# Front, score fold and fourth layer of a four-layer graph kernel rebuilt

## What was changed

The last adjacency tile of 74 rows is loaded in pieces of 64 and 10 rows. The weights are loaded by SP behind the adjacency, and no longer by POOL. Adjacency transposes go to two PSUM buffers in turn; ACT copies all blocks of tiles 8, 9 and 10. The first layer's scores come out of a matmul with hidden features stored transposed. PE adds up parts of the second layer's sums as soon as groups of its input are there, and the folding of weights comes behind those sums. The three groups of the second layer's norm are staggered by 7 steps each. V and the output weights are joined before the heads. The fourth layer weighs x instead of x @ W and applies W after the sums; its softmax weights are made in 2 column steps (1024 and 330) and the tail goes in two groups (8 and 3 tiles) whose steps alternate on DVE.

```diff
-SKEW1 = 6
+SKEW1 = (0, 7, 14)
+SLOTS = 8
+PIECES = ([(0, P)], [(0, D), (D, LAST)])
+BOTH_ON_ACT = (8, 9, 10)
...
-W3 = D + 3
+TAIL = [(0, 8), (8, T)]
...
-                sp.dma_start(STAGE[0:rows_of(t), t % STAGES, :], adj[t * P:t * P + rows_of(t), :]).then_inc(adj_in[t], 16)
+                for lo, hi in PIECES[t == T - 1]:
+                    sp.dma_start(STAGE[lo:hi, t % STAGES, :], adj[t * P + lo:t * P + hi, :]).then_inc(adj_in[t], 16)
+            for dst, weight, bias in ((QS, Qw, Qb), (KS, Kw, Kb), (VS, Vw, Vb)):
+                sp.dma_start(dst[0:D, :], weight).then_inc(w_in, 16)
+                sp.dma_start(dst[D:W2, :], bias.unsqueeze(0)).then_inc(w_in, 16)
+            sp.dma_start(W3S[:, :], W).then_inc(w_in, 16)
+            for k in range(2):
+                sp.dma_start(AW[:, k, :, :, :], a[k].rearrange("(s p c) h -> p s c h", s=2, c=4)).then_inc(w_in, 16)
+            sp.dma_start(A3[:, 0:1], a3[0:D, :]).then_inc(w_in, 16)
+            sp.dma_start(A3[:, 1:2], a3[D:2 * D, :]).then_inc(w_in, 16)
+            sp.dma_start(PWS[:, :, :], Pw.rearrange("(h d) o -> d h o", d=D)).then_inc(pw_in, 16)
+            sp.dma_start(PBB[:, :], Pb.partition_broadcast(P)).then_inc(pb_in, 16)
...
+            def cast(t):
+                act.wait_ge(adj_in[t], 16 * len(PIECES[t == T - 1]))
+                if t == T - 1:
+                    act.wait_ge(an_pads, 2)
+                nc.scalar.activation(AN[0:rows_of(t), t, 0:N], STAGE[0:rows_of(t), t % STAGES, :], ACT.Copy).then_inc(an_ready, 1)
+            def block_copied(t, both):
+                act.wait_ge(at_mm, t + 1)
+                blocks = PSTR[t % 2][:, 0:T * P].rearrange("p (j i) -> p j i", i=P)
+                if both:
+                    nc.scalar.activation(AT[:, 0:8, t * P:(t + 1) * P], blocks[:, 0:8, :], ACT.Copy)
+                nc.scalar.activation(AT[:, 8:T, t * P:(t + 1) * P], blocks[:, 8:T, :], ACT.Copy).then_inc(at_hi, 1)
...
+            block_copied(0, False)
+            for t in range(2, T):
+                cast(t)
+                block_copied(t - 1, t - 1 in BOTH_ON_ACT)
...
+            act.wait_ge(sel_step, 4)
+            for h in range(4):
+                nc.scalar.activation(LHS1[:, h, :], SEL[:, 1, h:h + 1].to_broadcast([P, NP]), ACT.Copy).then_inc(lhs_set, 1)
+            act.wait_ge(fold_mm, 1)
+            nc.scalar.activation(W32[:, :], PS[0:W2, 1, 0:4 * H], ACT.Copy)
+            nc.scalar.activation(SW[:, 0:1], PS[0:D, 1, 65:66], ACT.Copy)
+            nc.scalar.activation(SW[:, 2:3], PS[0:D, 1, 65:66], ACT.Copy, scale=-1.0)
+            nc.scalar.activation(SW[:, 1:2], PS[0:D, 1, 64:65], ACT.Copy).then_inc(fold_sb, 1)
...
-            wh_copy(1)
-            wh_copy(2)
+            act.wait_ge(max3_mm, 2)
+            nc.scalar.activation(C3[:, :], PS[:, 6, P:P + 2], ACT.Copy).then_inc(guard3, 1)
             act.wait_ge(guard3, 1)
...
+            nc.scalar.activation(S3[:, :], ST[:, :, 0], ACT.Exp, bias=C3[:, 1:2], scale=-0.8).then_inc(s3_exp, 1)
+            act.wait_ge(f_mm, 2)
+            nc.scalar.activation(R3[:, 0:8 * P], ACC[:, 0:8 * P], ACT.Exp, bias=C3[:, 1:2], scale=0.8).then_inc(r3_exp, 1)
+            act.wait_ge(acc_mm, 2)
+            nc.scalar.activation(XG[:, :, D - 1], ST[:, :, 0], ACT.Exp, bias=C3[:, 0:1]).then_inc(v3_exp, 1)
+            act.wait_ge(f_mm, 3)
+            nc.scalar.activation(R3[:, 8 * P:N], ACC[:, 8 * P:N], ACT.Exp, bias=C3[:, 1:2], scale=0.8).then_inc(r3_exp, 1)
...
+            block_copied(0)
+            block_copied(1)
+            scores()
+            block_copied(2)
+            block_copied(3)
+            block_copied(4)
+            attention_sums(0)
+            block_copied(5)
+            residual_sums(0)
+            block_copied(6)
+            variances(0)
+            block_copied(7)
+            input1(0)
+            attention_sums(1)
+            residual_sums(1)
+            variances(1)
+            attention_sums(2)
+            input1(1)
+            residual_sums(2)
+            variances(2)
+            input1(2)
+            dve.wait_ge(fold_sb, 1)
+            nc.vector.tensor_scalar(FREP[:, :], ONES[0:D, :], SW[:, 1:2], None, ALU.mult).then_inc(f_rows, 1)
+            nc.vector.tensor_scalar(NEG3[:, :], IDF[0:2, 0:1], -0.2, -0.8, ALU.mult, ALU.add).then_inc(neg3_set, 1)
...
-            dve.wait_ge(fold_sb, 1)
-            nc.vector.tensor_scalar(FREP[:, :], ONES[0:D, :], WA3[:, 0:1], None, ALU.mult).then_inc(f_rows, 1)
-            sums1(*GROUPS[0])
-            var_of(Y, *GROUPS[0])
-            scaled(X[2], *GROUPS[0]).then_inc(x_ready, 1)
-            for k in range(2 + NORM_STEPS + SKEW1):
-                for n, step in ((1, k), (2, k - SKEW1)):
-                    if 0 <= step < 2 + NORM_STEPS:
-                        layer1_step(step, n)
+            for k in range(2 + NORM_STEPS + SKEW1[-1]):
+                for n in range(len(GROUPS)):
+                    if 0 <= k - SKEW1[n] < 2 + NORM_STEPS:
+                        layer1_step(k - SKEW1[n], n)
...
+            def weights3(t, lo, hi):
+                nc.vector.scalar_tensor_tensor(Z[:, t, lo:hi], R3[:, lo:hi], S3[:, t:t + 1], AT[:, t, lo:hi],
+                                               ALU.max, ALU.mult).then_inc(p3_ready, 1)
+            dve.wait_ge(s3_exp, 1)
+            dve.wait_ge(r3_exp, 1)
...
-            for n, (lo, hi) in enumerate(GROUPS):
-                sums = group_bank(0, n, W2)
-                dve.wait_ge(num3_mm, n + 1)
-                link(nc.vector.reciprocal(RDEN[:, lo:hi], sums[:, :, D]))
-                link(nc.vector.tensor_tensor(NRM[:, lo:hi, :], sums[:, :, 0:D], wide(RDEN[:, lo:hi], hi - lo), ALU.mult))
-                nc.vector.tensor_scalar(CEN[:, lo:hi, :], NRM[:, lo:hi, :], 0.0, None, ALU.min).then_inc(elu_in, 1)
-                link(nc.vector.scalar_tensor_tensor(RES[:, lo:hi, :], NRM[:, lo:hi, :], 0.0, X[3][:, lo:hi, :], ALU.max, ALU.add))
-                dve.wait_ge(elu_exp, n + 1)
...
+            nc.vector.tensor_tensor(XG[:, :, 0:D - 1], X[3][:, :, 0:D - 1], XG[:, :, D - 1:D].to_broadcast([P, T, D - 1]), ALU.mult).then_inc(xv_ready, 1)
+            for t in range(1, T):
+                weights3(t, 0, 8 * P)
+            dve.wait_ge(r3_exp, 2)
+            for t in range(T):
+                weights3(t, 8 * P, N)
...
+            def tail_step(n, k):
+                lo, hi = TAIL[n]
...
+                    written[n] = tick(nc.vector.reciprocal(by_bank(RDEN[:, lo:hi].unsqueeze(2), n), sums[..., D:W2]))
+                elif k == 1:
+                    dve.wait_ge(chain, written[n])
+                    written[n] = tick(nc.vector.tensor_tensor(by_bank(NRM[:, lo:hi, :], n), sums[..., 0:D], by_bank(wide(RDEN[:, lo:hi], hi - lo), n), ALU.mult))
+                elif k == 2:
+                    dve.wait_ge(chain, written[n])
+                    nc.vector.tensor_scalar(CEN[:, lo:hi, :], NRM[:, lo:hi, :], 0.0, None, ALU.min).then_inc(elu_in, 1)
+                elif k == 3:
+                    written[n] = tick(nc.vector.scalar_tensor_tensor(RES[:, lo:hi, :], NRM[:, lo:hi, :], 0.0, X[3][:, lo:hi, :], ALU.max, ALU.add))
+                elif k == 4:
+                    dve.wait_ge(chain, written[n])
+                    dve.wait_ge(elu_exp, n + 1)
...
+            for k in range(6):
+                tail_step(0, k)
+            tail_step(1, 0)
+            for k in range(6, 10):
+                tail_step(1, k - 5)
+                tail_step(0, k)
+            for k in range(5, 10):
+                tail_step(1, k)
+            tail_step(0, 10)
+            tail_step(1, 10)
...
+            def sums1(tiles, lo, hi):
+                for it in tiles:
+                    for j in range(lo, hi):
+                        ins = mm(PSN1[:, it, 0:3 * D], AT[:, j, it * P:(it + 1) * P], XS[1][:, j, 0:3 * D],
+                                 start=j == 0 and it % 2 == 0, stop=j == T - 1 and (it % 2 == 1 or it == T - 1))
+                    if hi == T:
+                        ins.then_inc(sum1_mm, 1)
...
+            block_stored(0)
+            sums0(0)
+            scores()
+            for it in range(2, T):
                 adj_transposed(it)
-                pe.wait_ge(hid_read, 1)
-                sums(it - 1, W0, sum0_mm)
-            pe.wait_ge(at_lo, T)
-            pe.wait_ge(at_hi, T)
-            sums(T - 1, W0, sum0_mm)
-            idle_work(7, 5)
-            pe.wait_ge(w_in, 12 * 16)
+                block_stored(it - 1)
+                sums0(it - 1)
+            block_stored(T - 1)
+            sums0(T - 1)
+            pe.wait_ge(w_in, 11 * 16)
+            for c in range(4):
+                tr(PS[:, 6, c * W2:(c + 1) * W2], QS[:, c:c + 4 * (P - 1) + 1:4], IDF[0:W2, 0:W2])
+                tr(PS[:, 7, c * W2:(c + 1) * W2], KS[:, c:c + 4 * (P - 1) + 1:4], IDF[0:W2, 0:W2])
+            tr(PS[0:D, 7, 384:384 + D], W3S[:, :], IDF[0:D, 0:D]).then_inc(wts_mm, 1)
+            pe.wait_ge(x_ready, 1)
+            pe.wait_ge(sum0_read, 2)
```

(118 more changed lines are left out.)

380 lines of the change are left out of this document (168 added, 212 removed).

## The program it belongs to

```python
x = LN(x + L0(x, adj))    # softmax over neighbours; the neighbour feature is x[adj], that is x[1] wherever adj is 1
x = LN(x + adj @ x + x)   # L1: a plain sum over neighbours
x = LN(x + L2(x, adj))    # 8 heads; Q, K, V; scores by edge kind 0 or 1; leaky relu; softmax over all nodes; output @ Pw + Pb
x = LN(x + L3(x, adj))    # Wh = x @ W; e = leaky_relu(Wh@a1 [:, None] + Wh@a2 [None, :], 0.2)
                          # masked softmax over neighbours, attention @ Wh, elu
```

## Baseline

| what | us |
| --- | --- |
| kernel, median of 3 (lowest, highest) | 331.72 (328.56, 333.16) |
| the profiled execution | 331.38 |
| its span | 329.3 |
| busy PE, DVE, ACT, POOL | 291.4, 279.8, 239.5, 199.8 |
| layer 0 input of layer 1 complete, first sum of layer 1 starts | 50.46 |
| first pick of head 0 can start (first candidate from PE done) | 74.69 |
| last product of the third layer | 273.95 |
| last normed row of the third layer written (start of that DVE instruction) | 284.13 |
| softmax weights of the fourth layer (DVE) | 291.08 to 310.95 |

### Profiler output for the unedited kernel

The page is one execution under the profiler, slowest core; times in us unless marked ns, Lnnn a source line. Parts: engine busy times, 40 slices in busy tenths (PEclk is TensorE's granted clock), DMA queues, the critical chain, the costliest instruction groups (busy, mean ns, idle before and its releaser), DMA issues.

```text
span 329.3 us, 5024 instructions
## 1 busy us (share of the span) xinstructions
PE 291.4 (89%) x2056; PEld 176.9 (54%) x2062; DVE 279.8 (85%) x329; ACT 239.5 (73%) x157; POOL 199.8 (61%) x152
## 2 busy tenths in 40 slices
PE   6986499889989999999899899899999988999960
PEld 3776468554556456555565555564564555533330
DVE  5667675888899999999999999999999935489964
ACT  3658239363999999999999999999999971320110
POOL 8921131219999769979979889799699341200011
PEclk9699899986999999999999999999999999999995
DMA  6994000002020200100200200200000000000001
GB/s 215 323 298 166 23 3 0 2 7 91 2 84 2 77 9 0 57 30 0 86 0 2 84 2 0 84 2 2 0 2 1 0 2 0 0 2 0 0 16 26
DMA packets 6364, 14.01 MB, mean 43 GB/s; under 512 B 3845, under 2 KB 3885, under 8 KB 6343
## 3 DMA queue, kind: packets, MB, share of 16 engines
q1 hardware_dynamic: 5412, 12.99, 11.8%
q0 software_dynamic: 480, 0.65, 0.8%
q10 hardware_dynamic: 450, 0.07, 0.1%
HBM read 13.24 MB, written 0.39 MB: 41 GB/s over the span
## 4 chain that ended last, share of the span: by engine, by line
ACT 55%; DVE 18%; DMA 9%; PE 9%; issue 6%; POOL 2%; SPq 0%; POOLq 0%; DVEq 0%; ACTq 0%
ACT Z L454 28%; ACT Z L443 22%; DMA Z<-in_adj_dram 8%; DVE Z L820 6%; POOL STAT L292 2%; DVE STAT L554 2%; PE PS L876 2%; ACT NUM L463 2%; PE PS L986 1%; PE PS L999 1%; PE PS L845 1%; ACT Z L379 1%; DVE SQ L562 1%; DVE CEN L558 1%; DMA X<-in_x_dram 1%
## 5 line engine op out<-in xcount | busy, mean ns | idle before, releaser
L733 DVE COPY_PREDICATED Z<-AT,PS 128x1354 f32<-128x1354 uint16 x88 | 143.3, 1703 | 4.3 <-PE PS L986 1.6
L999 PE MATMUL PS<-Z,XG 128*64 128x384 f32 (+2 forms) x704 | 132.8, 463 | 2.4 <-ACT Z L454 2.4
L308 POOL TENSOR_SCALAR Z<-ROW,B 128x1354 f32<-128x1354 f32 x88 | 126.2, 1449 | 13.5 <-ACT ROW L427 7.6
L454 ACT ACTIVATE Z<-Z,NEGC 128x2708 f32<-128x2708 f32 (+1 forms) x40 | 109.3, 2773 | 0.3
L986 PE MATMUL PS<-TERMS,LHS 128*64 128x512 bf16 (+1 forms) x528 | 85.4, 364 | 4.6 <-DVE Z L733 4.4
L999 PEld LDWEIGHTS PS<-Z,XG 128*64 128x64 f32 (+1 forms) x704 | 62.9, 136 | 36.8 <-issue 19.8
L443 ACT ACTIVATE Z<-Z 128x2708 f32<-128x2708 f32 x32 | 78.3, 2450 | 0.0
L292 POOL TENSOR_TENSOR STAT<-STAT 128x4 f32<-128x4 f32 (+1 forms) x12 | 11.6, 966 | 91.4 <-DVE STAT L566 91.4
L986 PEld LDWEIGHTS PS<-TERMS,LHS 128*64 128x64 bf16 x528 | 38.1, 110 | 42.1 <-DVE Z L733 17.8
L316 POOL TENSOR_TENSOR Y<-Y,BACK 128x704 f32<-128x704 f32 x7 | 39.4, 5627 | 19.4 <-DVE BACK L752 19.4
L741 DVE SCALAR_TENSOR_TENSOR Z<-Z 128x4062 f32<-128x4062 f32 x8 | 35.1, 4385 | 0.0
(11 more groups left out here) (178 smaller groups left out, 225.8 us busy)
## 6 DMA issues: line engine op xcount, KB each, us to landing
Z<-in_adj_dram SPq DMA_DIRECT2D x10, 677.0 KB, 11.4
ROW<-a_rows_dram SPq DMA_DIRECT2D x7, 677.0 KB, 3.8
Z<-in_adj_dram SPq DMA_DIRECT2D x1, 391.4 KB
X<-in_x_dram SPq DMA_DIRECT2D x1, 320.0 KB
out_dram<-Y SPq DMA_DIRECT2D x2, 128.0 KB
ROW<-in_L_gnn_Qw_dram POOLq DMA_DIRECT2D x1, 128.0 KB, 6.0
ROW<-in_L_gnn_Kw_dram POOLq DMA_DIRECT2D x1, 128.0 KB, 6.6
ROW<-in_L_gnn_Vw_dram POOLq DMA_DIRECT2D x1, 128.0 KB, 7.4
```

What stands on the lines that cost most here:

```text
L308: nc.gpsimd.tensor_scalar(Z[:, t, 0:N], ROW0[h % 2][:, :], 1.0, B0[:, t, h:h + 1], ALU.mult, ALU.add).then_inc(z0_ready, 1)
L454: nc.scalar.activation(Z[:, lo:hi, 0:N], Z[:, lo:hi, 0:N], ACT.Exp, bias=NEGC[:, h:h + 1]).then_inc(p_ready, 1)
L733: nc.vector.copy_predicated(Z[:, t, 0:N], AT[:, t, 0:N].bitcast(U16), U[g % 2]).then_inc(z_ready, 1)
L999: ins = mm(out_ap, XG[0:k, t, :], lower(t, 6 * n + part, 6 * n + part + 2 * tiles - 1), start=first, stop=last)
```

## Expected

Three stretches (front, start of head 0, fourth layer) were taken to set the end, with the heads between at ACT's unchanged pace. Gains of 3 + 2 + 7 = 12 us gave 319.5 us, between 313 and 325.5.

## On the chip

Faster: a run takes 2.8% less time than it did.

The changed kernel takes 322.39 us (median of 4 runs, 321.26 to 324.68), the kernel before 331.55 us (4 runs, 328.56 to 333.16): ratio 0.9719, 95% interval 0.9677 to 0.976. Six later runs of the changed kernel on another chip had a median of 325.32 us (321.02 to 330.93) against 332.26, ratio 0.9727 (0.9675 to 0.9778); intervals leave disturbed runs out, medians do not. The profiled execution took 321.26 us, with a span of 319.5 us where it was 329.3.

A forecast was written before the change was run, and what follows sets the result against it.

The forecast's parts named there:

- The tail and the rest of the fourth layer: Fourth layer: 0.5 us ahead of the first weights, 1.5 in the weights, tail 15.9 to 10.7 us; together 7 us gained.
- The weights: Fourth layer's softmax weights, 19.87 us: eleven fewer instructions at an estimated 0.13 us each give 1.5 us.
- The load of the last adjacency tile: Front: split in two and without the weights beside it, this load should land some 5 us earlier.
- The second group's input: Front, second layer: DVE makes this input inside the next group's chain, which gives back about 2 us of gain.
- The front's gain that is left at the start of the heads: Front up to head 0's first pick: 3 us gained after much of the earlier load and sums is given back.
- DVE's wait for the folded weights: Front: DVE waits for PE's fold behind the sums before taking up the norms, giving back some 4 us.
- The projections: Start of head 0: 2.00 us on PE, with their copy on ACT, move from ahead of the first exp into an idle stretch.
- The gain at head 0's first exp: Start of head 0: ACT gains up to 3 us; 2 counted, since DVE is nearly as full over the heads.

## Looking back

### Why the prediction held in sum, and which of its steps failed

The forecast was 319.5 us in a range of 313 to 325.5, 12 us of gain; the kernel took 322.39 in four runs and 325.32 in six others, 9.2 and 6.9 us below the kernel before. The direction held, and so did the range, the second time by 0.2 us only. The main cause of the gain is the tail of the fourth layer: from the first reciprocal to the last row it took 15.88 us and now 10.24, which is 5.6 of the 9.8 us of span. With its two groups put one after the other it took 13.24 us. So alternation gives 3.0 us, mostly waits for POOL and ACT that fall from 3.26 to 0.91 us, and two groups in place of three give 2.6.

Behind head 0's first candidate 9 us were counted, and 8.3 came (256.0 us to the end, now 247.7, the same in both profiles of the changed kernel). Ahead of it 3 us were counted; 1.5 came in one profile, and in the other the candidate came 3.4 us later than before the change. The sum held because the first part is the larger, and because the range was wide enough for a loss of which the prediction knew nothing; that part is luck.

- **The tail and the rest of the fourth layer: right, with offsetting sizes.** 7 us were counted, and 6.6 came: 0.4 ahead of the first weight piece, 0.6 in the weights, 5.6 in the tail (15.9 to 10.7 was forecast). The weights were forecast to give 1.5 us by eleven fewer instructions, at an estimated 0.13 us each. They did give 1.4 (33 pieces took 19.87 us, 22 take 18.4), but the scaling of the features now stands among them and takes 0.8 of it back, so that from their start to the tail 19.8 us became 19.2.
- **The load of the last adjacency tile: right in direction, its size and what binds behind it not.** Its cast was to come 5 us sooner and came 4.0 sooner, at 32.80 us, with no wait for the load ahead of it. With the 74 rows loaded in one piece again the cast waited for the DMA again, until 34.99, and the second layer's last sums started 3.2 us later than in the changed kernel; whole runs spread too widely (322.7 to 336.5 us) to give this a finer size. That the cast was not back at 36.80 says that the shape of the transfer is one cause among others. The second layer's sums over the last input came 3.5 us sooner. Neither the load nor the cast sets them any more, but the chain of norms on DVE: from 25.09 us, when PE has the first group's sums ready, DVE waits 0.63 and 1.02 us for POOL and for nothing else. The second group's input, made inside the third group's chain, was counted at 2 us; from DVE's first instruction on the third group's sums to the last sums on PE it is 8.8 us where it was 7.7, so 1.1 came.
- **The front's gain that is left at the start of the heads: wrong in size and in reason.** 3 us were counted at head 0's first candidate; 1.5 us were left in the first profile, and in a second profile of the same kernel the candidate came 3.4 us later than before the change (76.73 against 73.35). The loss had been put down to DVE's wait for the folded weights. That wait is there, 4.88 us, but it is nearly off the path: with it moved behind the norms, DVE finished them 3.9 us sooner after the last sums began, the first candidate came 28.2 us after them, where the unedited kernel had 24.9 and 29.7 in two profiles, and the kernel took 324.77 us. Three things in its place:
  - **The row copies on ACT.** Before the change ACT was through with its eight row copies (at 58.17 us) when the first group's transposes came (59.75). Now four of them, 5.16 us, stand behind the folding. With DVE's wait moved, the transposes came 3.0 us sooner, but ACT took up the transposed rows 11.5 us after the start of the last sums in both kernels, right behind the last row copy. This is read from the traces; no run moved the row copies.
  - **The clock of TensorE**, of which the prediction had no word. The change leaves PE with 0.8 us of work from 52 to 56 us, where the kernel before filled its gaps with idle matmuls and full sums. The granted clock falls from 1.00 to 0.50 there, and dependent short matmuls follow: at 0.50 16 projections take 3.67 us and not 2.00. Two profiles of the changed kernel agree to 0.1 us up to 47 us; the one in which the clock came back at 60 us ends 4.9 us sooner than the one in which it stayed at 0.50. With 17 more idle matmuls in the gap the clock held until about 63 us, the stretch from the last sums to the first candidate took 25.6 and not 29.7 us, and the kernel took 321.04 us, ratio 0.9641 against 0.9727 for the unedited one (the intervals overlap by 0.0013). The clock acts earlier too: in six profiles whose front is the same up to there, the last sums started at 46.4 to 47.0 us where it read 0.72 from 12 to 24 us, at 45.1 and 45.2 where it read 0.86, and at 43.4 where it read 1.00.
  - **The projections.** They were said to move into an idle stretch. They do not: they stand between the first and the second group's transposes, on the path. Put into PE's true gap ahead of the first group, they left a stretch of 26.1 us, at the same low clock at which the unedited order takes 29.7.
- **The gain at head 0's first exp: right.** 2 us were counted for the projections that no longer stand ahead of it, and from the first candidate to the first exp it is 8.8 us where it was 10.6. The heads then pass it on whole: the last normed row of the third layer is 3.2 us sooner, the first exp was 3.3 sooner. But the projections that left head 0 stand in the front's path now; by the numbers above that takes back what is gained here, or more. This is argued from the stretches: the kernel with only the projections put back ahead of the first exp was not run.

On the clock, the Trainium skill, "TensorE: Matmul & The Clock Gate", section "Part 1: The HAM clock gate", says that this gate knows two levels only, 2.4 and 1.2 GHz, and that activity of the engine releases the upper one. By that, values between 0.50 and 1.00 in a window are shares of time at either level; the windows here agree, being 0.50 or 1.00 wherever nothing changes.

What stays open: why the clock came back between 60 and 68 us in one profile and not in the other, and why it differs from 12 to 24 us, with the same instructions. In the runs without a trace the time goes with the mean granted clock (0.948 in the two fastest of ten, at 321.0 and 321.3 us, 0.938 to 0.940 in five between 324.5 and 326.1, 0.931 at 330.9), but which stretch it fell in is not on record. The projections in the gap were not tried together with the idle matmuls.

### What to carry to other kernels

When a change takes matmuls away from a stretch, also those that only kept the engine occupied, read the granted clock of that stretch window by window: a shorter queue of work can leave the matmuls behind it at half speed, here at a cost of 4.9 us between two executions. When short dependent steps of several groups end a kernel, let the groups alternate and make them few: most of the waits for other engines vanish behind the other group's work. A wait that is long in the profile need not be on the path: the next engine may be held by other work just as long, here ACT by its row copies. Moving the wait alone shows it.

### What was not expected of the hardware

Two executions of one kernel, alike to 0.1 us until 47 us, differed by 4.9 us at the end; the clock of PE had returned after a gap in one and not in the other. Work on PE alone did not bring it back: from 60 to 76 us PE was busy for 15.8 of 16 us in the second profile, with 55 matmuls, most of them float32, and the clock stayed at 0.50. And one transfer of 74 rows lasted 14.7 us from issue to landing (22.1 to 36.8), and once the other tiles had landed the DMA engines together moved only 35 to 78 GB/s, where they had moved up to 416.
